# One more PE product for the attention's output bias, in place of GpSimd's addition to the rows of x

## The chip, the core and the metric

The kernel runs on one core of a Trainium2 chip. The metric is the device time of one execution in microseconds: before the change 1297.64, the median of 3 runs (1297.45 to 1297.73). The profile is one further execution, recorded by the hardware profiler.

## What is computed

Two layers of a gated cross-attention network on x of 4 x 1024 rows by 256 columns, with 77 context rows for each of the 4 batches. Each layer has an attention and a feed-forward: in layer 0 one with ternary weights and quantised rows, in layer 1 a mixture of 8 experts, two for each row. The attention, cut to what matters (16 heads of 16 columns):

```python
q = layernorm(x) @ Wq + bq;  k = ctx @ Wk + bk;  v = ctx @ Wv + bv
a = softmax(q @ k.T / 4, axis=-1) @ v          # per head
x = x + tanh(g_xattn[l]) * (a @ Wo + bo)       # l = 0, 1
```

The change is about `bo`, a row of 256 numbers for each layer.

## The kernel before

One program holds, in order, attention 0, the feed-forward of layer 0, attention 1, the router and dispatch of layer 1, and the experts. Every engine has its own program in the source (`block.tensor` is PE, `block.scalar` ACT, `block.vector` DVE, `block.gpsimd` GpSimd, which the profile calls POOL, `block.sync` SP); they wait for each other by semaphores alone. x stays in SBUF as the tile `X`, 128 partitions by 32 row tiles by 256 columns. Working tiles lie in `WE` and `area`, which is why the profile names those two; `ps` is PSUM, 8 banks.

Numbers that must be more exact than 16 bits are split into a high and a low 16-bit part, and products are made of hi x hi, hi x lo and lo x hi. The output weights `WO` are such a pair, scaled by 32 (`WS`).

An attention begins with a preparation (`prep`, DVE from L986, ACT from L761, PE from L355, GpSimd from L1533). DVE splits keys and values, then multiplies the bias row `bosr` with the gate (L999, result `gbo`) and signals `bq_ready`; ACT waits for that signal before its first copy of transposed rows (L817 of group 0). Then DVE makes the low parts of the query and output weights (L1002, twice, signal `wsplit`), for which PE waits before its first query products (L412 to L418). At the same time GpSimd multiplies the low keys with a mask (L1539, eight instructions), and DVE the high ones (L1007, four). The queries go from PE through ACT (L821) to DVE (L1049).

The rows of x are then worked off in 8 groups of 512 rows for each layer. A half (`half`) is the attention of one group; it has ten slots. In slot n PE makes scores (L489 to L492), ACT two exponentials of them (L798 and L801), DVE or GpSimd the low part of the result (DVE L1103 in slots 4, 6 and 8, GpSimd L1579 in the others), and PE the products with the values (L506). What else a half does lies in the slots that the table `SLOTS` gives: for the next group the transposes of x (L394), queries and maxima of scores (PE L438, DVE L1056 and, at the end, PE's transposes of the maxima, L447); for the group after next the layer norm (DVE L1029 to L1041, GpSimd L1546, L1547, and `x_lo`, L1551); for the group before, its output: GpSimd `c_lo` (L1555), PE's transposes, DVE `ctx_lo` (L1081), PE `project` in two parts (L472, twelve products each), and DVE `add_out` (L1087). A further job of GpSimd for the group before is `add_bias` (L1559, behind slot 5): it adds `gbo` to the group's 1024 numbers a partition of `X`. DVE's `add_out` waits for it by the semaphore `xb_ready`.

Halves 0 and 1 of a layer are written out, halves 2 to 5 are a loop of two rounds, halves 6 and 7 are written out again; half 6 has no norm of a later group, half 7 no next group. Half 0 of a layer has no output job. In layer 0, DVE also quantises feed-forward weights in halves 0 and 1, and makes the first batch's norm for the feed-forward in halves 6 and 7 (`front`, L1149 to L1160; GpSimd `scales`). Behind half 7 the output of group 7 follows alone, the tail.

```python
def add_bias(gi, i):
    xt = X[:, bass.ds(i * GT, GT), :]
    G.tensor_tensor(xt, xt, gbo.unsqueeze(1).to_broadcast([P, GT, D]), ALU.add).then_inc(sem("xb_ready"), 1)
```

## Time and profile before

| | |
|---|---|
| median of 3 runs | 1297.64 us |
| the profiled execution's own time | 1299.17 us |
| its span, first to last instruction | 1297.1 us |
| PE, busy | 1018.9 us (79%) |
| DVE, busy | 941.3 us (73%) |
| GpSimd (POOL), busy | 641.3 us (49%) |
| ACT, busy | 581.6 us (45%) |
| mean granted clock of PE | 0.873 |

How to read it: a row of a timeline gives the start in us from the span's start, the duration, the engine, the line of the kernel, the operation, the tiles written and read, the shapes, and how many instructions of the same form are merged; in brackets the idle time of the engine before it and what ended it. A row of groups has, behind the bar, the busy time in us with the mean in ns, and behind the next one the idle time before. The chain of waits is followed back from the last instruction, at each step to what released it; a row of it has start, duration, engine and line. Instructions of one engine overlap a little: the next one starts some 0.08 us before the recorded end of the one in front. A matmul's recorded duration is longer than the step from one to the next.

### The profile page before, as it was taken

How to read it: one execution, taken by the hardware profiler on the slowest of the kernel's cores; microseconds unless marked ns; L12 is line 12 of the kernel's file. 1: busy time of each engine (PE TensorE's matmuls, PEld its weight loads, DVE VectorE, ACT ScalarE, POOL GpSimd, SP SyncE). 2: the span in 40 equal slices, each digit the busy share in tenths (PEclk: the TensorE clock that was granted, in tenths of full speed). 3: DMA queues.
4: the chain of work that ended last, by engine and by line, in shares of the span. 5: the costliest groups of instructions: out<-in, count | busy, mean ns of one | idle time of the engine just before them, and what ended most of it. 6: DMA issues, size and time to landing. Idle time of an engine off the chain costs nothing.

```text
span 1297.1 us, 29724 instructions
## 1 busy us (share of the span) xinstructions
PE 1018.9 (79%) x9299; PEld 739.2 (57%) x9300; DVE 941.3 (73%) x2061; ACT 581.6 (45%) x995; POOL 641.3 (49%) x500
## 2 busy tenths in 40 slices
PE   6668899765655665898998432489999999999996
PEld 3335555442333442455555322368888888888886
DVE  4788887849888869688886598746666666666664
ACT  1435555427876983465556165022222333333321
POOL 4246566733654544566566455024455444445444
PEclk6789999977766887999999755589999999999998
DMA  8000000022111100000000186212222323323231
GB/s 264 1 1 2 2 1 0 1 69 84 39 44 49 49 1 1 1 2 2 1 0 2 41 262 215 57 34 48 45 41 45 49 44 47 47 41 49 43 48 17
DMA packets 49295, 57.99 MB, mean 45 GB/s; under 512 B 10643, under 2 KB 43797, under 8 KB 49109
## 3 DMA queue, kind: packets, MB, share of 16 engines
q0 software_dynamic: 15168, 19.50, 9.3%
q1 hardware_dynamic: 28692, 29.35, 7.2%
q10 hardware_dynamic: 5376, 8.39, 1.8%
q8 instruction: 34, 0.56, 0.2%
q14 instruction: 25, 0.20, 0.1%
HBM read 40.30 MB, written 18.74 MB: 46 GB/s over the span
## 4 chain that ended last, share of the span: by engine, by line
PE 52%; DVE 28%; issue 7%; ACT 6%; POOL 4%; DMA 2%; DVEq 1%; SPq 0%; POOLq 0%; ACTq 0%
PE ps L721 16%; PE ps L735 16%; DVE WE L1056 4%; DVE area L1103 4%; PE ps L438 2%; PE ps L506 2%; PE ps L489 2%; PE ps L492 1%; PE ps L491 1%; PE ps L490 1%; DVE WE L1039 1%; PE ps L709 1%; ACT WE L858 1%; PE ps L472 1%; DVE area L1320 1%
## 5 line engine op out<-in xcount | busy, mean ns | idle before, releaser
L946 ACT ACTIVATE X<-ps,b1t 128x256 f32<-128x256 f32 x312 | 131.0, 471 | 330.5 <-PE ps L721 330.5
L1673 POOL DMA_INDIRECT out<-area x78 | 129.9, 1665 | 204.7 <-DMA out<-area 111.3
L721 PE MATMUL ps<-area,WE 128*128 128x256 f16 x1872 | 216.5, 276 | 5.7 <-DVE area L1432 3.4
L735 PE MATMUL ps<-WE,X 128*128 x1872 | 210.6, 273 | 0.0
L721 PEld LDWEIGHTS ps<-area,WE 128*128 x1872 | 183.6, 99 | 35.4 <-issue 11.1
L1579 POOL TENSOR_TENSOR area<-WE,area 128x512 f16<-128x512 f32 (+1 forms) x112 | 139.1, 1249 | 114.3 <-ACT WE L801 114.2
L735 PEld LDWEIGHTS ps<-WE,X 128*128 128x128 f16 x1872 | 181.6, 98 | 20.3
L798 ACT ACTIVATE area<-ps 128x512 f16<-128x512 f32 (+1 forms) x160 | 95.9, 599 | 139.4 <-PE ps L492 137.3
L1056 DVE TENSOR_REDUCE WE<-ps 128x8 bf16<-128x616 f32 x128 | 101.1, 795 | 39.5 <-PE ps L438 38.9
L1665 POOL DMA_INDIRECT area<-rows,area x82 | 83.8, 1022 | 65.1 <-DVE area L1468 30.3
L1451 DVE TENSOR_TENSOR X<-X 128x512 f16<-128x512 f32 x156 | 108.4, 695 | 5.4
L506 PEld LDWEIGHTS ps<-WE,area 128*128 128x128 f16 (+1 forms) x1920 | 69.6, 97 | 60.4 <-DVE area L1103 28.4
L1447 DVE CAST X<-X 128x512 f16<-128x512 f32 x156 | 67.0, 430 | 50.5 <-ACT X L946 44.8
L506 PE MATMUL ps<-WE,area 128*128 128x51 f16 (+3 forms) x1920 | 78.5, 187 | 31.6 <-DVE area L1103 24.3
L801 ACT ACTIVATE WE<-ps 128x512 f32<-128x512 f32 (+1 forms) x160 | 95.4, 596 | 10.3 <-DVE area L1103 10.3
L1616 POOL TENSOR_TENSOR WE<-area,WE 128x1024 f32 (+1 forms) x32 | 70.0, 2192 | 27.8 <-ACT WE L909 27.8
L438 PE MATMUL ps<-WE 128*128 128x308 f16 (+1 forms) x256 | 59.9, 320 | 24.9 <-DVE WE L1056 19.9
L615 PE MATMUL ps<-k,WE 128*128 128x128 f16 x256 | 27.7, 274 | 56.0 <-ACT WE L865 53.7
L1461 DVE COPY area<-area 128x1 int32 (+1 forms) x78 | 12.0, 154 | 79.8 <-PE ps L735 73.0
L489 PE MATMUL ps<-WE 128*128 128x512 f16 (+1 forms) x160 | 63.6, 397 | 2.2 <-ACT WE L825 1.8
L1103 DVE TENSOR_TENSOR area<-WE,area 128x512 f16<-128x512 f32 (+1 forms) x48 | 60.5, 1260 | 4.5 <-ACT WE L801 4.4
L492 PE MATMUL ps<-WE,indt 128*128 128x512 bf16 (+1 forms) x160 | 63.1, 395 | 0.0
(220 smaller groups left out, 1973.7 us busy)
## 6 DMA issues: line engine op xcount, KB each, us to landing
area<-ew SPq DMA_DIRECT2D x16, 512.0 KB, 3.8
area<-ew ACTq DMA_DIRECT2D x16, 512.0 KB, 5.4
rows<-area SPq DMA_DIRECT2D x8, 512.0 KB, 3.1
out<-X SPq DMA_DIRECT2D x8, 512.0 KB, 6.0
X<-x SPq DMA_DIRECT2D x3, 1024.0 KB, 11.5
area<-fw SPq DMA_DIRECT2D x2, 1024.0 KB, 11.3
area<-rows,area POOLq DMA_INDIRECT x82, 2.8
out<-area POOLq DMA_INDIRECT x78, 3.8
```

The costliest lines, as they stand in the source:

```text
L489: T.matmul(o, KB[:, b, 0, g, cols], qT[:, par, 0, g, :], start=True, stop=False)
L506: last = T.matmul(o, PP[0:rows, (NSLOT * par + n) % NPB, a, t * P:(t + 1) * P], V[0:rows, b, n, w * 3 * VW:(w + 1) * 3 * VW], start=c == 0 ...
L721: last = T.matmul(ps[:, H1 + q, (m % 2) * ST:(m % 2 + 1) * ST], lw, xsT[:, par, w, c, :], start=n == 0, stop=n == 5)
L735: last = T.matmul(ps[:, YB2[s_], 0:D], hid[:, par, w, m * ST + s_ * P:m * ST + (s_ + 1) * P], rw, start=n == 0, stop=n == 3 * MC - 1)
L798: A.activation(PP[0:rows, (NSLOT * par + n) % NPB, 0, :], src, ACT.Exp, scale=HD ** -0.5 / WS)
L801: A.activation(PT[0:rows, n % 2, :], src, ACT.Exp, scale=HD ** -0.5 / WS).then_inc(sem("p_ready"), 1)
L946: last = A.activation(gel[:, q, v * ST:(v + 1) * ST], ps[:, 1 + q, v * ST:(v + 1) * ST], ACT.Gelu, bias=b1t[:, bass.ds(e * MC + 2 * q + v, ...
L1056: V_.tensor_reduce(mx[:, t, g * HG:(g + 1) * HG], ps[:, bank:bank + 2, 0:4 * NK].rearrange("p a (h k) -> p a h k", k=NK), AX.X, ALU.max, n ...
L1103: V_.tensor_tensor(PP[0:rows, buf, 1, :], PT[0:rows, n % 2, :], PP[0:rows, buf, 0, :], ALU.subtract).then_inc(sem("plo_dve"), 1)
L1451: V_.tensor_tensor(hid[:, par, 1, q * 512:(q + 1) * 512], gel[:, q, :], hid[:, par, 0, q * 512:(q + 1) * 512], ALU.subtract).then_inc(sem( ...
L1579: G.tensor_tensor(PP[0:rows, buf, 1, :], PT[0:rows, n % 2, :], PP[0:rows, buf, 0, :], ALU.subtract).then_inc(sem("plo_pool"), 1)
L1673: G.indirect_dma_start(out, bass.IndirectOffsetOnAxis(ap=scatter_now[:, par, s_:s_ + 1], axis=0), yb[:, par, s_, :], None, bounds_check=B ...
```

## The change

The bias leaves the rows of x. It is now a matrix `bo2` of 128 rows by 256 columns in 16 bits, whose first row is the high part of 32 `bo`, the second its low part, and all others zero. DVE makes it in the preparation: the high part, the low part, the low part masked to partition 1 (`row1`), and their sum with the high part masked to partition 0 (`row0`); a memset makes `ones16`, 128 x 128 ones. Each projection of 128 rows begins with one more product, of `ones16` with `bo2`, into the same accumulation; the gate and the scale then apply to it in `add_out` with the rest. GpSimd's `add_bias` and DVE's wait for it are gone. The two masks are two more columns of the constants.

```diff
--- before.py
+++ after.py
@@ -55,7 +55,7 @@
 
 
 C_MASKK, C_MASKV, C_ONE = 0, HG, HG + 6 * NC5
-C_CODE, C_IOTA, C_END = HG + 12 * NC5, HG + 12 * NC5 + NT, HG + 12 * NC5 + NT + P
+C_CODE, C_IOTA, C_END = HG + 12 * NC5, HG + 12 * NC5 + NT, HG + 12 * NC5 + NT + P + 2
 H_IDF, H_IDB, H_UP, H_ONES, H_END = 0, P, 2 * P, 3 * P, 4 * P
 
 
@@ -67,7 +67,7 @@
     "pe": {"xh": 0, "xl": 0, "q0": 1, "q1": 1, "max": (5, 6, 7, 8, 9, 10, 11, 12), "mt": 16, "ch": 10, "cl": 11, "p0": 14, "p1": 16},
     "act": {"x": 0, "q0": 2, "q1": 2, "c": 7, "mt": 9},
     "dve": {"x": 1, "q0": 3, "q1": 3, "max": (3, 3, 3, 4, 4, 5, 6, 7), "stats": 1, "attend": 4, "c": 6, "out": 9, "norm": 6},
-    "pool": {"c": 4, "rsqrt": 4, "bias": 5, "x": 7, "lo": (0, 1, 2, 3, 5, 7, 9)},
+    "pool": {"c": 4, "rsqrt": 4, "x": 7, "lo": (0, 1, 2, 3, 5, 7, 9)},
 }
 
 
@@ -144,6 +144,7 @@
         maskone = k32[:, C_ONE:C_ONE + 6 * NC5]
         code = k32[:, C_CODE:C_CODE + NT]
         iota = k32[:, C_IOTA:C_IOTA + P]
+        row0, row1 = k32[:, C_IOTA + P:C_IOTA + P + 1], k32[:, C_IOTA + P + 1:C_IOTA + P + 2]
         GA = [0, 1]
         GF = [2, 3]
         GX = [4, 5]
@@ -154,7 +155,8 @@
         V = ar.take([B, KC * NC5, 6 * VW], F16)
         WQ = ar.take([2, KC, D], F16)
         WO = ar.take([2, KC, D], F16)
-        gbo = ar.take([D])
+        bo2 = ar.take([D], F16)
+        ones16 = ar.take([P], F16)
         xn = ar.take([GT, D])
         stats = ar.take([TB, 6])
         mv = ar.take([TB, 2])
@@ -183,6 +185,7 @@
         bvr = pr.take([D], F32, 1)
         one1 = pr.take([P], F32, 1)
         bosr = pr.take([D])
+        bhi, blo = pr.take([D], F16), pr.take([D], F16)
 
 
         fr = Arena()
@@ -466,11 +469,12 @@
                     for v in range(2):
                         t = 2 * u + v
                         o = ps[:, WT + u, v * D:(v + 1) * D]
+                        T.matmul(o, ones16, bo2, start=True, stop=False)
                         n = 0
                         for a, w in ((0, 0), (0, 1), (1, 0)):
                             for c in range(KC):
                                 last = T.matmul(o, cT[:, a, c, t * P:(t + 1) * P], WO[:, w, c, :],
-                                                start=n == 0, stop=n == 5)
+                                                start=False, stop=n == 5)
                                 n += 1
                     last.then_inc(sem("o_ps"), 1)
                 return c_hi, c_lo, lambda: project(0), lambda: project(1)
@@ -996,7 +1000,11 @@
                     dve.wait_ge(sem("vhi_ready"), B * l + b + 1)
                     V_.tensor_tensor(vs[0:NK, b, 1, :], ps[0:NK, 4 + b, 0:D], vs[0:NK, b, 0, :], ALU.subtract).then_inc(sem("vlo_ready"), 1)
                 dve.wait_ge(sem("prep_in"), 16 * PREP_DMAS * (l + 1))
-                V_.tensor_scalar(gbo, bosr, gsc[:, GX[l]:GX[l] + 1], None, ALU.mult).then_inc(sem("bq_ready"), 1)
+                link(V_.tensor_scalar(bhi, bosr, WS, None, ALU.mult))
+                link(V_.scalar_tensor_tensor(blo, bosr, WS, bhi, ALU.mult, ALU.subtract))
+                link(V_.tensor_scalar(blo, blo, row1, None, ALU.mult))
+                V_.scalar_tensor_tensor(bo2, bhi, row0, blo, ALU.mult, ALU.add)
+                V_.memset(ones16, 1.0).then_inc(sem("bq_ready"), 1)
                 for n, (w, dst) in enumerate(((0, WQ), (3, WO))):
                     dve.wait_ge(sem("whi_ready"), 2 * l + n + 1)
                     V_.scalar_tensor_tensor(dst[:, 1, :, :], wraw[:, w, :, :], WS, dst[:, 0, :, :],
@@ -1082,7 +1090,6 @@
 
             def add_out(l, gi, i, u):
                 dve.wait_ge(sem("o_ps"), 2 * gi + u + 1)
-                dve.wait_ge(sem("xb_ready"), gi + 1)
                 xt = X[:, bass.ds(i * GT + 2 * u, 2), :]
                 V_.scalar_tensor_tensor(xt, ps[:, WT + u, :].rearrange("p (t d) -> p t d", t=2), gsc[:, GA[l]:GA[l] + 1], xt,
                                         ALU.mult, ALU.add).then_inc(sem("att_out"), 1)
@@ -1554,10 +1561,6 @@
                 hold(pool, "chi_ready", gi + 1)
                 G.tensor_tensor(cs[1], cx.rearrange("p t d -> p (t d)"), cs[0], ALU.subtract).then_inc(sem("clo_ready"), 1)
 
-            def add_bias(gi, i):
-                xt = X[:, bass.ds(i * GT, GT), :]
-                G.tensor_tensor(xt, xt, gbo.unsqueeze(1).to_broadcast([P, GT, D]), ALU.add).then_inc(sem("xb_ready"), 1)
-
             def scales(b):
                 hold(pool, "fvar_ready", b + 1)
                 var = fmv[:, :, 1]
@@ -1582,8 +1585,6 @@
                         c_lo(gi - 1)
                     if stats_next and n == at["rsqrt"]:
                         rsqrt(gi + 2)
-                    if back and n == at["bias"]:
-                        add_bias(gi - 1, i - 1)
                     if stats_next and n == at["x"]:
                         x_lo(gi + 2)
                     for job in (extra or {}).get((par, n), ()):
@@ -1605,7 +1606,6 @@
                 loop(1, B - 1, 2, lambda b: batch(l, b))
                 batch(l, B - 1, last=True)
                 c_lo(NG * (l + 1) - 1)
-                add_bias(NG * (l + 1) - 1, NG - 1)
 
             def weights_lo(e, ch):
 
@@ -1709,7 +1709,8 @@
             c32[:, C_ONE + 6 * c + j] = own
     ids = CODE0 + np.arange(NT) * P + p[:, None]
     c32[:, C_CODE:C_CODE + NT] = ids.astype(np.uint16).view(np.float16)
-    c32[:, C_IOTA:] = np.arange(P)
+    c32[:, C_IOTA:C_IOTA + P] = np.arange(P)
+    c32[:, C_IOTA + P], c32[:, C_IOTA + P + 1] = p == 0, p == 1
     one_f, one_b = 0x3C00, 0x3F80
     c16 = np.zeros((P, H_END), np.uint16)
     c16[:, H_IDF:H_IDF + P] = np.eye(P) * one_f
```

On DVE in the preparation, before (numbers left out; `area` and `WE` hold all tiles here, `k` the constants):

```order
L997 TENSOR_TENSOR WE<-ps,WE 77x256 x4
L999 TENSOR_SCALAR WE<-area,gsc 128x256
L1002 SCALAR_TENSOR_TENSOR WE<-WE 128x512 x2
L1045 COPY WE<-ps 128x1024
L1007 TENSOR_TENSOR WE<-WE,k 128x616 x4
```

and with the change:

```order
L1001 TENSOR_TENSOR WE<-ps,WE 77x256 x4
L1003 TENSOR_SCALAR area<-area 128x256
L1004 SCALAR_TENSOR_TENSOR area<-area 128x256
L1005 TENSOR_SCALAR area<-area,k 128x256
L1006 SCALAR_TENSOR_TENSOR WE<-area,k 128x256
L1007 MEMSET WE 128x128
L1010 SCALAR_TENSOR_TENSOR WE<-WE 128x512 x2
L1053 COPY WE<-ps 128x1024
L1015 TENSOR_TENSOR WE<-WE,k 128x616 x4
```

The one instruction in front of the split of the weights (L1002, now L1010) has become five.

On PE in a half of the attention, around the two projections, before:

```order
L472 MATMUL ps<-WE,area 128x256 x12
L506 MATMUL ps<-WE,area 128x51 x12
L447 MATMUL ps<-k,WE 128x128 x4
L472 MATMUL ps<-WE,area 128x256 x12
L506 MATMUL ps<-WE,area 128x51 x12
```

and with the change:

```order
L472 MATMUL ps<-WE 128x256
L476 MATMUL ps<-WE,area 128x256 x6
L472 MATMUL ps<-WE 128x256
L476 MATMUL ps<-WE,area 128x256 x6
L510 MATMUL ps<-WE,area 128x51 x12
L450 MATMUL ps<-k,WE 128x128 x4
L472 MATMUL ps<-WE 128x256
L476 MATMUL ps<-WE,area 128x256 x6
L472 MATMUL ps<-WE 128x256
L476 MATMUL ps<-WE,area 128x256 x6
L510 MATMUL ps<-WE,area 128x51 x12
```

Each projection has two products more (L472), and stands where it stood between the products with the values.

## Rows read from the trace of the kernel before

**Rows 1.** The page, the chain that ended last, shares by engine.

```profile
PE 52%; DVE 28%; issue 7%; ACT 6%; POOL 4%; DMA 2%; DVEq 1%; SPq 0%; POOLq 0%; ACTq 0%
```

**Rows 2.** Groups of GpSimd's instructions by line and form, the addition outside the loop.

```profile
L1559 POOL TENSOR_TENSOR X<-X,WE 128x1024 f32<-128x1024 f32 x8 | 19.7, 2459 | 0.0
```

**Rows 3.** Timeline of GpSimd in half 2 of layer 0.

```profile
129.15 2.35 POOL L1559 TENSOR_TENSOR X<-X,WE 128x1024 f32 x1
131.46 1.16 POOL L1579 TENSOR_TENSOR area<-WE,area 128x512 f16<-128x512 f32 x1
136.67 2.13 POOL L1551 TENSOR_TENSOR WE<-WE 128x1024 f16<-128x1024 f32 x1 [4.05 <-DVE WE L1041]
```

**Rows 4.** Timeline of DVE in the same half.

```profile
130.40 0.88 DVE L1071 TENSOR_TENSOR WE<-ps,WE 128x128 f32<-128x128 f32 x4
...
131.91 1.25 DVE L1103 TENSOR_TENSOR area<-WE,area 128x512 f16<-128x512 f32 x1
...
136.40 0.79 DVE L1056 TENSOR_REDUCE WE<-ps 128x8 bf16<-128x616 f32 x1
137.11 2.23 DVE L1103 TENSOR_TENSOR area<-WE,area 128x512 f16<-128x512 f32 x1
```

**Rows 5.** Timeline of ACT in the same half, slot 7's second exponential.

```profile
130.65 0.59 ACT L801 ACTIVATE WE<-ps 128x512 f32<-128x512 f32 x1
```

**Rows 6.** Timeline of DVE, two instructions with GpSimd idle.

```profile
265.36 0.68 DVE L1103 TENSOR_TENSOR area<-WE,area 128x512 f16<-128x512 f32 x1
...
288.52 0.35 DVE L1238 TENSOR_SCALAR WE<-WE,gsc 128x256 f32<-128x256 f32 x1
```

**Rows 7.** Chain of waits, half 6 of layer 1, the second projection.

```profile
700.79 1.31 PE ps L472 x12
```

**Rows 8.** Timeline of PE, layer 0's tail.

```profile
277.27 5.02 PE L472 MATMUL ps<-WE,area 128*128 128x256 f16 x24 [0.87 <-DVE area L1081]
```

**Rows 9.** Timeline of PE in halves 1 and 2 of layer 0.

```profile
113.27 0.48 PE L506 MATMUL ps<-WE,area 128*128 128x51 f16 x12 [0.33 <-DVE area L1103]
...
137.25 0.40 PE L447 MATMUL ps<-k,WE 128*128 128x128 bf16 x4
...
139.48 0.58 PE L506 MATMUL ps<-WE,area 128*128 x12 [0.52 <-DVE area L1103]
```

**Rows 10.** Timelines of GpSimd, DVE and PE, preparation of layer 0.

```profile
19.99 10.39 POOL L1539 TENSOR_TENSOR WE<-WE,k 128x616 f16<-128x616 f16 x8
...
25.26 0.80 DVE L999 TENSOR_SCALAR WE<-area,gsc 128x256 f32<-128x256 f32 x1
25.98 3.33 DVE L1002 SCALAR_TENSOR_TENSOR WE<-WE 128x512 f16<-128x512 f32 x2
...
29.37 0.61 PE L412 MATMUL ps<-WE 128*128 128x512 f16 x1 [2.06 <-DVE WE L1002]
```

**Rows 11.** Timelines of GpSimd, DVE, PE and ACT, preparation of layer 1.

```profile
490.38 12.06 POOL L1539 TENSOR_TENSOR WE<-WE,k 128x616 f16<-128x616 f16 x8
...
496.69 6.41 DVE L1007 TENSOR_TENSOR WE<-WE,k 128x616 f16<-128x616 f16 x4
503.02 1.40 DVE L1049 SCALAR_TENSOR_TENSOR WE<-ps,bcol,WE 128x512 f16<-128x512 f32 x2
...
496.22 0.39 PE L412 MATMUL ps<-WE 128*128 128x512 f16 x1 [2.82 <-DVE WE L1002]
...
500.71 0.69 ACT L821 ACTIVATE WE<-ps,bcol 128x512 f16<-128x512 f32 x1 [1.68 <-PE ps L418]
```

**Rows 12.** Timeline of all engines, half 7 of layer 0.

```profile
257.21 2.34 POOL L1559 TENSOR_TENSOR X<-X,WE 128x1024 f32<-128x1024 f32 x1
257.42 2.15 DVE L1157 SCALAR_TENSOR_TENSOR area<-area 128x8 f32<-128x8 f32 x1
```

**Rows 13.** Timelines of DVE and PE, half 7 of layer 1.

```profile
713.96 2.04 DVE L1103 TENSOR_TENSOR area<-WE,area 128x512 f16<-128x512 f32 x1
...
715.51 0.38 PE L492 MATMUL ps<-WE,indt 128*128 128x512 bf16 x1
```

## The prediction

> **What bounds the kernel now.** I read the chain of waits first, then the groups of the removed instruction's line, then the timelines of the stretches where the edited lines run. The chain is shared, PE 52% and DVE 28%, and GpSimd holds 4% of it [rows 1]; so what GpSimd loses counts only where another engine stood behind it. The removed addition runs 16 times, half of them outside the loop at 2.46 us [rows 2], the others at 2.35 [rows 3]; that is no gain yet.
>
> In a half of the attention loop the reader is to see DVE busy without a break towards its slot 8. Under the addition (129.15 to 131.50, [rows 3]) DVE works on `ps`, and its four L1071 products take 0.88 us [rows 4]: nothing waits. GpSimd's low part of slot 7 follows at 131.46, but its input comes from ACT at 131.24 [rows 5], so the addition delayed it by 0.2 us at most. DVE's slot 6 then stands behind that low part, 1.25 us in place of 0.68 for the same instruction alone [rows 4, 6], and slot 8 stands behind `x_lo` until 138.80, 2.23 us [rows 3, 4]. Both waits stay, since the instruction in front is not the addition. The two engines exclude each other where DVE reads SBUF in these forms, and every such wait lasts as long as what is left of one GpSimd instruction.
>
> **The change, part by part.**
>
> *The addition in the loop.* Slot 7's low part starts 0.22 us after ACT's end; the hand-over needs most of it (PE follows DVE's slot 8 at 139.48, 0.14 us behind its end; [rows 4, 9]). So 0 to 0.08 us a half is gained, over the ten halves that both project and search maxima (1 to 5 of each layer) 0 to 0.8; I take 0.2. DVE's dropped wait for `xb_ready` costs nothing: the addition ended at 131.50, DVE adds the projection after slot 8, at 139.34.
>
> *The 64 products.* Twelve products of 256 columns take 1.31 us at the fast clock [rows 7], 0.109 each; 24 took 5.02 us at the slow one in the tail, 0.209 each [rows 8]. A projection gets two, so +0.22 us, a half +0.44. In the loop the first projection's 0.22 is covered because PE must wait anyway for the last maximum, which DVE ends at 137.19, before the transposes at 137.25; the second's by the wait for DVE's slot 8, 0.52 us in this half and 0.33 in the tightest [rows 4, 9]. If that cover were gone, ten halves would lose 4.4 us. Behind the loop there are no more maxima for some of the time: in layer 1's half 6 the products are on the chain [rows 7], and I take half 7 of both layers likewise, +0.44 each. Half 6 of layer 0 I take as covered by DVE's extra work for the feed-forward (+0.4 if not). In the two tails the chain is the projection itself, 4 products at 0.209: +0.84 in each layer, half of that at the fast clock.
>
> *The bias rows.* DVE's L999 becomes four linked instructions and a memset, ahead of L1002, whose result PE needs for the first queries. In layer 0 L1002 ends at 29.31 and PE starts at 29.37; GpSimd meanwhile runs its eight key products back to back, 19.99 to 30.38, 1.30 us each, and is in the fifth when L999 is issued at 25.26 [rows 10]. The two L1002 take 3.33 us where they would need 0.60 each alone (0.68 less the 0.08 us by which neighbours overlap; [rows 6, 10]): each waits 1.07 us for one GpSimd instruction. I price the new ones likewise. The low row and the sum (each with two SBUF inputs, half as long as L1002): 0.32 + 1.07 = 1.39. The masked low row, a tensor_scalar: at most 0.35 alone [rows 6]; being 16-bit I take 0.2, + 1.07 = 1.27. The memset of 128 columns: at most half of 0.35, 0.17. The first one takes L999's place. Layer 0: only three GpSimd instructions are left, and the new ones use them up, so the two L1002 run free: 1.39 + 1.27 + 1.39 + 0.17 - 2 x 1.07 = +2.08 us for the queries. ACT's first copy waits for `bq_ready`, now behind the memset, but PE needs it only together with L1002, which is later still: nothing.
>
> The Trainium skill, "VectorE: DVE Perf Modes", the section with the perf-mode tier table, lets a 16-bit tensor_scalar in SBUF run at four elements a cycle. By an estimate from its 693 ns for 2048 elements the masked low row alone would take 0.23 us where I have 0.2, and the sum would change by under 0.1 us; no row of before has this form.
>
> Layer 1: GpSimd's eight run from 490.38 to 502.44, and six are left after the one that L999 waits for, so the two L1002 wait too: +1.39 + 1.27 + 1.39 = +4.05 for the first query (the memset reads no tensor and I take it as lying beside GpSimd, as the readers of `ps` do; if it waited as well, +1.1). But DVE wasn't waiting for the queries there. It left L1007 at 503.10, since those four were held up as well (6.41 us), and its second L1049 began 0.70 after the first, at 503.72, while ACT had had the second query ready at 501.40 [rows 11]. After: ACT ends at 501.40 + 4.05 = 505.45, so +1.73 us. On DVE alone the delay would be 4.05 less three waits that L1007 no longer has, 0.84: the lower bound. The upper one: the query products all at the slow clock, 12 x 0.42 = 5.0 us in place of 4.49 (496.22 to 500.71), so +0.5 in each layer.
>
> *Where the addition did hold DVE up.* In layer 0's last half DVE issues L1157, eight columns, at 257.42, 0.2 us behind the start of the addition; it ends at 259.57, with it [rows 12], and slot 4, PE and ACT follow it. Alone so small an instruction takes at most 0.2 us (the memset's bound), so 1.95 us come back. In layer 1's last half slot 6 stands behind the addition, 2.04 in place of 0.68 us, 1.36 gained on DVE; but PE's scores in front of the values start their last product at 715.51 and would let the values begin at some 715.7, against 716.0: 0.3 us [rows 13].
>
> *The sum.* Layer 0: 2.08 - 1.95 + 0.44 + 0.84 = +1.4. Layer 1: 1.73 + 0.44 + (0.44 - 0.3) + 0.84 = +3.1. Loop: -0.2. Together +4.3 us against the profiled execution's 1299.17 (span 1297.10): 1303.5 there; against the median of 1297.64, which is 1.5 lower, **1301.9 us**. Its own range is 1299.4 (tails at the fast clock -0.8, layer 1's whole 1.36, loop 0.8) to 1304.3 (slow queries +1.0, half of layer 0's return lost because another GpSimd instruction stands there +1.0, half 6 uncovered +0.4).
>
> **The rivals.**
>
> *The new DVE instructions stay together.* GpSimd gets the SBUF side only if it comes in between two linked instructions. If DVE keeps it from the first to the last, the cost is their own work, 0.32 + 0.2 + 0.32 + 0.17 = 1.0 in layer 0 in place of 2.1, and the lower bound of 0.84 in place of 1.7 in layer 1: 1301.9 - 2.0 = 1299.9, no change that can be told. Against it: the two L1002, with no link between them, were both held up [rows 10], as L1007's four were [rows 11]. It decides at the very first link.
>
> *The freed side of SBUF pays in every half.* If slot 7's low part gets done before DVE comes to slot 6 at 131.91, slot 6 takes 0.68 in place of 1.25, and ten halves give back 0.57 each: 1301.9 - 5.7 + 0.2 = 1296.4. It needs a start 0.7 us earlier, before 130.8. Against it: ACT ends the input at 131.24 [rows 5]; for it: 2.35 us fall out of an engine whose every instruction can block another. [...]
>
> *PE's products aren't covered.* If the values or the transposes in the loop follow each other on PE without the waits read above, 0.44 us go into ten halves: 1301.9 + 4.4 = 1306.3. For it: the tightest margin is 0.33 against 0.22; against it: both covers end on DVE, and the products don't feed them.
>
> **How the numbers follow.** What a measurement can tell from no change is 0.2%, 2.6 us: slower begins at 1300.2. The forecast has 0.60, of which 0.08 fall below that line; the instructions that stay together 0.17, all no change; the freed side 0.10, of which 0.06 are faster (with a smaller cost in the preparation it passes the line) and 0.04 no change; PE uncovered 0.13, slower. So faster 0.06, same 0.29, slower 0.65. The range, 1298.5 to 1305.0, takes in the forecast and the first rival with their bounds; left out are the freed side and most of the last, some 0.2.
>
> **What would show it.** In the new profile: the loop's halves keep their length to 0.1 us; the masked low row and the sum, in both preparations, last over 1 us each while GpSimd's key products run; the first query product starts about 2.1 us later in layer 0 and, measured from the preparation's start, 4 in layer 1; L1157 in layer 0's last half takes 0.2 us; 28 products in each tail. It would be wrong if the halves of the loop changed by 0.3 us or more, or if the new DVE instructions ran in under 0.4 us each.

## The result and the profile after

The changed kernel takes **1303.22 us** (median of 5 runs, 1302.28 to 1306.59) where the kernel before took 1297.64 (5 runs beside them, 1297.27 to 1299.46): a ratio of 1.0044, 95% interval 1.0029 to 1.0060, slower by 5.6 us. A second set gave 1302.98 against 1297.99, 1.0031 (1.0017 to 1.0046). The forecast was 1301.9 in a range of 1298.5 to 1305.0.

One execution against one other says little here: the profiled one of the changed kernel (1302.28, span 1300.1) is only 3.1 us above the profiled one of before. So both kernels were profiled twice, and the table gives, for each stage, the time between two landmarks read from the timelines of GpSimd and DVE. K is the start of GpSimd's first key product, q the start of the second low query half (L1049, now L1057), a2 the first addition of a projection in half 2, a5, a6 and a7 the second one in halves 5 to 7, e the end of the tail's last one.

| stage (us) | before | before, 2nd | after | after, 2nd | difference of means | forecast |
|---|---|---|---|---|---|---|
| start to K, layer 0 | 19.99 | 19.79 | 19.21 | 19.42 | -0.58 | 0 |
| K to a2: preparation | 119.27 | 118.01 | 120.91 | 121.87 | +2.75 | +2.08 |
| a2 to a5: loop | 79.21 | 79.20 | 79.13 | 79.13 | -0.08 | -0.1 |
| a5 to a6 | 29.59 | 29.59 | 30.12 | 30.52 | +0.73 | 0 |
| a6 to a7 | 22.37 | 22.37 | 21.07 | 21.61 | -1.03 | -1.95 + 0.44 |
| a7 to e: tail | 12.65 | 12.54 | 13.33 | 13.27 | +0.71 | +0.84 |
| e to K of layer 1: feed-forward | 207.30 | 207.44 | 207.00 | 207.22 | -0.26 | 0 |
| K to q: preparation, layer 1 | 13.30 | 13.30 | 15.31 | 15.17 | +1.94 | +1.73 |
| q to first addition of half 1 | 68.26 | 68.26 | 69.73 | 69.72 | +1.46 | 0 |
| from there to a5: loop | 105.33 | 105.34 | 105.31 | 105.23 | -0.07 | -0.1 |
| a5 to a7 | 43.12 | 43.12 | 43.65 | 43.65 | +0.53 | +0.44 + 0.44 - 0.3 |
| a7 to e: tail | 13.68 | 13.55 | 14.10 | 14.07 | +0.47 | +0.84 |
| e to the end: router, experts | 559.44 | 559.33 | 557.68 | 557.68 | -1.70 | 0 |
| sum | | | | | +4.9 | +4.3 |

The end is that of the last instruction that counts as busy. Start to K, the feed-forward and the last row hold no edit. The first two show what executions differ by of themselves; of the last row's 1.7 us, 1.2 are the same in both executions of either kernel (below, in the runs without the addition).

On the page of the changed kernel the chain is shared as it was [rows 1]:

```profile
PE 51%; DVE 27%; issue 8%; ACT 6%; POOL 4%; DMA 2%; DVEq 1%; another core or an unknown queue 0%; SPq 0%; POOLq 0%; ACTq 0%
```

Timelines of DVE, GpSimd and PE in the preparation of layer 0 of the changed kernel (start, length, engine, line, operation, out<-in, shapes, count, and in brackets the idle time ahead), and last the weight splits of its second execution:

```profile
23.16 0.94 DVE L1003 TENSOR_SCALAR area<-area 128x256 f16<-128x256 f32 x1
24.14 1.32 DVE L1004 SCALAR_TENSOR_TENSOR area<-area 128x256 f16<-128x256 f32 x1
25.49 1.12 DVE L1005 TENSOR_SCALAR area<-area,k 128x256 f16<-128x256 f16 x1
26.65 1.35 DVE L1006 SCALAR_TENSOR_TENSOR WE<-area,k 128x256 f16<-128x256 f16 x1
27.97 0.17 DVE L1007 MEMSET WE<- 128x128 f16 x1
28.06 2.16 DVE L1010 SCALAR_TENSOR_TENSOR WE<-WE 128x512 f16<-128x512 f32 x2
...
19.21 9.86 POOL L1546 TENSOR_TENSOR WE<-WE,k 128x616 f16<-128x616 f16 x8
...
30.27 0.61 PE L415 MATMUL ps<-WE 128*128 128x512 f16 x1 [5.07 <-DVE WE L1010]
```
```profile
29.45 1.22 DVE L1010 SCALAR_TENSOR_TENSOR WE<-WE 128x512 f16<-128x512 f32 x2
```

The reader is to see that the three new instructions last 1.1 to 1.35 us each, and that the memset, with nothing to read, lasts 0.17 beside GpSimd. The two weight splits (L1010) take 2.16 us here, since one of them still meets a GpSimd product; in the second execution, where DVE comes to them later, they take 1.22, as the forecast had it. PE's first query product stood 9.38 us behind GpSimd's first key product before [rows 10], and stands 11.06 behind it now. In layer 1, where GpSimd has more of its eight products left, both weight splits are held up:

```profile
495.85 1.34 DVE L1006 SCALAR_TENSOR_TENSOR WE<-area,k 128x256 f16<-128x256 f16 x1
497.17 0.17 DVE L1007 MEMSET WE<- 128x128 f16 x1
497.26 3.19 DVE L1010 SCALAR_TENSOR_TENSOR WE<-WE 128x512 f16<-128x512 f32 x2
...
506.08 0.75 DVE L1057 SCALAR_TENSOR_TENSOR WE<-ps,bcol,WE 128x512 f16<-128x512 f32 x1 [1.12 <-ACT WE L825]
...
490.77 10.75 POOL L1546 TENSOR_TENSOR WE<-WE,k 128x616 f16<-128x616 f16 x8
...
500.50 0.61 PE L415 MATMUL ps<-WE 128*128 128x512 f16 x1 [6.71 <-DVE WE L1010]
```

First key product to first query product: 5.84 us before [rows 11], 9.73 now, in both executions of either kernel. DVE then waits 1.12 us for ACT's second query half, where before it came to it late.

DVE in layer 0's last half, the instruction that took 2.15 us beside the addition [rows 12]:

```profile
259.16 0.17 DVE L1164 SCALAR_TENSOR_TENSOR area<-area 128x8 f32<-128x8 f32 x1
```

PE behind the second projection in halves 2 and 3 of layer 0 (L510 is the values' line), and in layer 0's tail:

```profile
140.34 0.58 PE L510 MATMUL ps<-WE,area 128*128 x12 [0.30 <-DVE area L1110]
...
166.44 0.48 PE L510 MATMUL ps<-WE,area 128*128 x12 [0.22 <-DVE area L1110]
...
276.86 0.37 PE L472 MATMUL ps<-WE 128*128 128x256 f16 x1 [0.88 <-DVE area L1089]
277.03 1.48 PE L476 MATMUL ps<-WE,area 128*128 128x256 f16 x6
```

In half 2 the wait for slot 8 has shrunk from 0.52 [rows 9] to 0.30, by the price of two products; the loop keeps its length. In the tail PE's wait for the low part is as long as before (0.88 us, 0.87 in [rows 8]), and the products come on top.

### The profile page after: what moved, and what is told of

It is laid out like the page before. It is cut to its first block, busy times and chain, and to the rows that moved or that the text cites. A ratio compares the mean times of both kernels' runs of the same rounds, so it can differ in the third digit from the quotient of the medians.

```text
span 1300.1 us, 29745 instructions
## 1 busy us (share of the span) xinstructions
PE 1014.8 (78%) x9303; PEld 743.0 (57%) x9364; DVE 938.9 (72%) x2069; ACT 581.4 (45%) x995; POOL 606.4 (47%) x484
## 4 chain that ended last, share of the span: by engine, by line
PE 51%; DVE 27%; issue 8%; ACT 6%; POOL 4%; DMA 2%; DVEq 1%; another core or an unknown queue 0%; SPq 0%; POOLq 0%; ACTq 0%
PE ps L725 16%; PE ps L739 15%; DVE WE L1064 4%; DVE area L1110 4%; PE ps L441 2%; PE ps L510 2%; PE ps L493 2%; PE ps L494 1%; PE ps L495 1%; DVE WE L1047 1%; PE ps L713 1%; ACT WE L862 1%; PE ps L476 1%; PE ps L496 1%; ACT WE L864 1%
## 5 line engine op out<-in xcount | busy, mean ns | idle before, releaser
L1673 POOL DMA_INDIRECT out<-area x78 | 133.6, 1712 | 200.8 <-DMA out<-area 114.8
L510 PE MATMUL ps<-WE,area 128*128 128x51 f16 (+3 forms) x1920 | 78.6, 187 | 31.2 <-DVE area L1110 21.5
L510 PEld LDWEIGHTS ps<-WE,area 128*128 128x128 f16 (+1 forms) x1920 | 69.6, 97 | 58.1 <-DVE area L1110 26.0
L493 PE MATMUL ps<-WE 128*128 128x512 f16 (+1 forms) x160 | 64.0, 400 | 2.6 <-ACT WE L829 1.8
L494 PE MATMUL ps<-WE 128*128 128x512 f16 (+1 forms) x160 | 63.2, 395 | 0.0
L495 PE MATMUL ps<-WE 128*128 128x512 f16 (+1 forms) x160 | 63.0, 394 | 0.0
```

The lines of the kernel that those rows point to most:

```text
L493: T.matmul(o, KB[:, b, 0, g, cols], qT[:, par, 0, g, :], start=True, stop=False)
L510: last = T.matmul(o, PP[0:rows, (NSLOT * par + n) % NPB, a, t * P:(t + 1) * P], V[0:rows, b, n, w * 3 * VW:(w + 1) * 3 * VW], start=c == 0 ...
L1673: G.indirect_dma_start(out, bass.IndirectOffsetOnAxis(ap=scatter_now[:, par, s_:s_ + 1], axis=0), yb[:, par, s_, :], None, bounds_check=B ...
```

## The experiments

Eleven runs were made, in three groups, each beside runs of the kernel before on the same chip (its medians there: 1297.99, 1298.15 and 1298.10). Each line of the table is to be compared with its own group; a difference between kernels of two groups is rougher.

| run | median us | ratio to before, 95% |
|---|---|---|
| changed kernel again | 1302.98 | 1.0031 (1.0017 to 1.0046) |
| no addition | 1292.64 | 0.9959 (0.9942 to 0.9975) |
| build without products | 1299.26 | 1.0010 (1.0001 to 1.0019) |
| keys wait for the build | 1302.65 (one run) | |
| kernel before again | 1298.32 | 0.9999 (0.9987 to 1.0010) |
| no addition, again | 1293.52 | 0.9970 (0.9958 to 0.9982) |
| build on GpSimd | 1298.54 | 1.0006 (0.9992 to 1.0019) |
| build in DVE's gap | 1298.39 | 1.0001 (0.9988 to 1.0013) |
| products twice | 1305.28 | 1.0062 (1.0048 to 1.0076) |
| build on GpSimd, hoisted | 1296.35 | 0.9988 (0.9978 to 0.9998) |
| the same, output weights later | 1296.28 | 0.9986 (0.9977 to 0.9995) |

**The changed kernel again.** No edit.

> The changed kernel as it is, on the chip of the next three runs, so that they can be compared with it. Theory (the sum of the prediction): 2 to 8 us slower than the kernel before, some 5 likely. Rival (the two profiled executions differ by only 3.1 us, so part of the medians' 5.6 us is the choice of runs): 2 to 3 us.

Measured: 5.0 us over before. The 3.1 us between the first two profiled executions were chance; the second pair is 6.7 apart (spans of 1302.1 and 1295.4).

**The addition taken away.** In the kernel before:

```diff
-                dve.wait_ge(sem("xb_ready"), gi + 1)
...
-                    if back and n == at["bias"]:
-                        add_bias(gi - 1, i - 1)
...
-                add_bias(NG * (l + 1) - 1, NG - 1)
```

> The kernel before without GpSimd's addition and without the wait for it; nothing takes its place, so the output bias is left out of the computation. It prices what the removal alone gives back. Theory: 1.95 us in layer 0's last half, where the eight-column instruction stood behind the addition, 0.3 in layer 1's last half, 0.2 in the loop: 2.4 us faster than before. Rival 1, the freed side of SBUF pays in every half: another 5.7 us, some 8 faster. Rival 2, the addition cost nothing anywhere: within 0.5 us of before. In the profile: the eight-column instruction takes 0.2 us by the theory, 2.15 by rival 2.

> The kernel before without GpSimd's addition, once more; the output bias is left out. The first set gave 5.4 us (interval 3.2 to 7.5) in place of 2.4, while the halves that the addition stood in gave 2.0 and 0.34 in the profile; its profiled execution had the first value products at the full clock, so that the preparation ended 4 us early. Theory: 2.0 and 0.3 us again in the last halves, loop within 0.1, and the rest lies in stages without an edit and goes with the clock; time 2 to 5 us under the kernel before. Rival: something lasting beyond those halves, found in the same stage of both executions.

Measured: 5.4 and then 4.6 us faster. The forecast 2.4 lies outside the first set's interval (3.2 to 7.5 us) and at the very edge of the second's (2.3 to 5.5), so the removal gave back more than the theory has. The profiles do hold the theory's part: from a6 to a7 of layer 0 both executions take 20.4 us in place of 22.37 (-2.0), with L1157 (now L1156) at 0.17 us; in layer 1's last two halves -0.34; and the loop keeps its length. What lies beyond that is in no half of the loop: DVE's slot 6 in half 2 takes 1.21 us without the addition (1.25 with it, [rows 4]), so the freed side pays nothing there. Both executions gain another 0.7 to 0.8 in layer 0's tail, where the 24 products meet the faster clock sooner (4.26 and 4.18 us in place of 5.02, [rows 8]). DVE in the second execution:

```profile
130.12 1.21 DVE L1102 TENSOR_TENSOR area<-WE,area 128x512 f16<-128x512 f32 x1
...
255.56 0.17 DVE L1156 SCALAR_TENSOR_TENSOR area<-area 128x8 f32<-128x8 f32 x1
```

A further 1.2 us lie in the router, and there the rival (something lasting in one stage of both executions) is right. DVE and GpSimd in the router's first rows, before and then in the changed kernel:

```profile
747.41 1.06 DVE L1311 TENSOR_SCALAR area<-X,area 128x256 f32 x3 [0.27 <-issue]
748.99 2.37 DVE L1318 CAST area<-area 128x1024 f16<-128x1024 f32 x1
...
748.69 4.65 POOL L1616 TENSOR_TENSOR WE<-area,WE 128x1024 f32 x2 [2.46 <-ACT WE L909]
```
```profile
753.47 0.68 DVE L1325 CAST area<-area 128x1024 f16<-128x1024 f32 x1
...
753.53 5.67 POOL L1616 TENSOR_TENSOR WE<-area,WE 128x1024 f32 x2 [2.47 <-ACT WE L913]
```

In both executions of the kernel before, DVE stands idle for 0.27 us ahead of the cast, comes to it 0.30 us behind GpSimd's product, and the cast takes 2.37 us. In all eleven executions of the other kernels, every one of them without the addition and without DVE's wait for it, the idle time is missing, DVE is 0.06 us ahead, the cast takes 0.68, and some 20 us later the router is 1.0 to 1.4 us earlier. Why DVE stands idle there isn't shown. What is left of the gain differs between the two executions or is small.

**The build alone.** In the changed kernel:

```diff
-                        T.matmul(o, ones16, bo2, start=True, stop=False)
...
-                                                start=False, stop=n == 5)
+                                                start=n == 0, stop=n == 5)
```

> The changed kernel with VectorE's build of the two bias rows, but without the 64 products that would use them; the bias is left out of the computation. Against the run without the addition it prices the build, and the changed kernel against it prices the products. Theory: the build costs 3.8 us (2.08 in layer 0, 1.73 in layer 1) and the products 2.2 to 3.0 (two tails at 0.84 with the slow clock or 0.44 with the fast one, the last halves 0.44 each), so this run lies 1.4 us above the kernel before and some 3 below the changed one. Rival 1, the build is cheap (1.8 us or less): this run is 0.6 us below before, and the products cost over 5. Rival 2, the products are not covered in the loop: they cost 7 us, and this run lies 2 us below before, so that build and removal together give time back.

Measured: 1.3 us over before, where 1.4 was expected, but by misses that cancel: the removal gives back more (above), and against the two runs without the addition the build costs 5.7 to 6.6 us in place of 3.8. In the profile, against the second execution without the addition, K to a2 is 121.17 against 117.97 us (+3.2) and K to q of layer 1 14.84 against 13.31 (+1.5). The products cost 1302.98 - 1299.26 = 3.7 us by the medians, where 2.2 to 3.0 were expected.

**The keys wait.** In the changed kernel's `prep`, GpSimd:

```diff
+                pool.wait_ge(sem("bq_ready"), l + 1)
                 for b in range(B):
                     pool.wait_ge(sem("klo_ready"), KC * (l + 1))
```

> The changed kernel with one wait more: in both preparations GpSimd begins its eight key products only when VectorE has built the bias rows. Nothing is left out. It shows whether it is GpSimd's products that make the build's instructions long. Theory: the low row and the sum then take 0.3 to 0.4 us each in place of 1.32 and 1.35, the masked low row at most 0.3 in place of 1.12, in both layers. Rival (the forms themselves, or the links between them, are slow): they stay above 1 us. The whole time says little here, since the keys start later and then stand beside the weight splits.

DVE and GpSimd in layer 0's preparation, and DVE in layer 1's:

```profile
24.06 0.28 DVE L1003 TENSOR_SCALAR area<-area 128x256 f16<-128x256 f32 x1
24.38 0.42 DVE L1004 SCALAR_TENSOR_TENSOR area<-area 128x256 f16<-128x256 f32 x1
24.84 0.29 DVE L1005 TENSOR_SCALAR area<-area,k 128x256 f16<-128x256 f16 x1
25.16 0.48 DVE L1006 SCALAR_TENSOR_TENSOR WE<-area,k 128x256 f16<-128x256 f16 x1
...
25.86 11.27 POOL L1547 TENSOR_TENSOR WE<-WE,k 128x616 f16<-128x616 f16 x7 [5.94 <-DVE WE L1007]
...
494.10 0.42 DVE L1004 SCALAR_TENSOR_TENSOR area<-area 128x256 f16<-128x256 f32 x1
494.56 0.28 DVE L1005 TENSOR_SCALAR area<-area,k 128x256 f16<-128x256 f16 x1
494.88 0.48 DVE L1006 SCALAR_TENSOR_TENSOR WE<-area,k 128x256 f16<-128x256 f16 x1
```

The same instructions with the same links take 0.42, 0.29 and 0.48 us without GpSimd beside them; the links are innocent. (The low row and the sum are above the 0.3 to 0.4 expected.) So GpSimd adds 0.90, 0.83 and 0.87 to them. The time stays where it was: GpSimd now begins its keys later, and DVE's own four key products take 6.41 us beside them (28.46 to 34.87) where they took 2.91 in the changed kernel (30.74 to 33.65).

**The kernel before again.** No edit.

> The kernel before, once more, for a second profiled execution and for the spread between two sets of runs of one kernel: within 1 us of the other set. Two readings are tried on its profile. Theory: layer 1's first half has no slow stretch of the clock some 24 us after the clock came back in the preparation (in the kernel before there was none, in the three kernels with the build on VectorE ahead of the queries there was one each time, and 1.3 to 1.5 us were lost with it). Rival: that stretch comes and goes by itself, and is as likely here.

The median is 0.2 us from that of the runs beside it. No slow stretch of the clock in layer 1's first half in this second execution either, but the theory falls by the second run without the addition. Windows of PE (us, busy time and matmuls, granted clock, DMA share, GB/s), of the changed kernel, then of the kernel before without the addition (its second execution), then of the kernel before:

```profile
545.00:550.00 5.00, 2.57 (x34) 0.91 0.00 0
550.00:555.00 5.00, 4.76 (x50) 0.75 0.00 0
```
```profile
540.00:545.00 5.00, 2.84 (x25) 0.76 0.01 3
545.00:550.00 5.00, 4.65 (x53) 0.90 0.00 0
```
```profile
545.00:550.00 5.00, 3.65 (x41) 1.00 0.01 3
550.00:555.00 5.00, 4.65 (x47) 1.00 0.00 0
```

The clock falls to its lower level for a while in half 0 of the second, which has no build; in the 5 us before, PE had been busy for 3.7, no less than in the other two (3.5). The same program's first execution has no such stretch, and takes 68.28 us from q to the first addition of half 1 where the second takes 69.66. So the stretch comes and goes with one program, and costs 1.4 us when it comes. Over all thirteen profiled executions it came in eight, among them three more (the keys that wait, the build in DVE's gap, and the output weights later) in which DVE builds nothing beside GpSimd's keys.

**The build moved away, twice.** GpSimd builds the rows behind its keys (six instructions, the first two shown; L1003 to L1006 go):

```diff
                 last.then_inc(sem("kb_ready"), 1)
+                pool.wait_ge(sem("v_ready"), KC * B * l + 1)
+                pool.wait_ge(sem("prep_in"), 16 * PREP_DMAS * (l + 1))
+                link(G.tensor_scalar(bosr, bosr, WS, None, ALU.mult))
+                link(G.tensor_copy(bhi, bosr))
...
+                G.tensor_tensor(bo2, bhi, blo, ALU.add).then_inc(sem("bo_ready"), 1)
```

> The changed kernel with the bias rows built by GpSimd (six instructions) behind its key products and behind VectorE's first masked values, so that VectorE reads PSUM and at most one tile of SBUF meanwhile; PE waits for them once ahead of the first half. Nothing is left out. Theory: the build's whole price goes (3.9 us of queries in layer 1, which end as 2.0 on VectorE and a further 1.4 in a slow stretch of the clock; 1.3 to 1.9 in layer 0), so 4 to 5.5 us under the changed kernel: 1297 to 1299, level with the kernel before. Rival 1, the price is only the 2.0 + 1.5 read on VectorE and the slow stretch comes all the same: 3.5 less, 1299.5. Rival 2, GpSimd's six instructions hold up VectorE or the next statistics: little or nothing gained, 1302 to 1304.

Or DVE builds them, between its two low query halves:

```diff
                 q_lo(NG * l, 0, 0)
+                link(V_.tensor_scalar(bhi, bosr, WS, None, ALU.mult))
+                link(V_.scalar_tensor_tensor(blo, bosr, WS, bhi, ALU.mult, ALU.subtract))
+                link(V_.tensor_scalar(blo, blo, row1, None, ALU.mult))
+                V_.scalar_tensor_tensor(bo2, bhi, row0, blo, ALU.mult, ALU.add).then_inc(sem("bo_ready"), 1)
                 q_lo(NG * l, 0, 1)
```

> The changed kernel with VectorE's four build instructions moved behind its first low query half, into the 0.9 to 1.1 us in which it waits for ScalarE's second half; GpSimd's key products are over by then. Nothing is left out. Theory: the four take 0.3, 0.45, 0.3 and 0.5 us there (1.3 together with their links' gaps) in place of 4.9, of which 0 to 0.4 us is not covered in each layer: 4 to 5 us under the changed kernel, 1297.5 to 1299.5. Rival: the weight splits and keys that they made room for wait for GpSimd all the same and end as late as in the changed kernel: under 1.5 us gained, 1301 to 1303.

Measured: 1298.54 and 1298.39, some 4.5 us under the changed kernel (which ran in another group) and level with the kernel before. The theory of both holds. GpSimd's six in layer 1 (kernel with the build on GpSimd), then DVE's four in layer 0 (kernel with the build in the gap):

```profile
502.72 0.88 POOL L1549 TENSOR_SCALAR area<-area 128x256 f32<-128x256 f32 x1 [1.13 <-DVE WE L1029]
...
506.28 0.67 POOL L1554 TENSOR_TENSOR WE<-area 128x256 f16<-128x256 f16 x1
517.95 0.23 POOL L1558 TENSOR_SCALAR WE<-WE 128x4 f32<-128x4 f32 x1 [11.00 <-DVE WE L1037]
```
```profile
33.37 0.28 DVE L1019 TENSOR_SCALAR area<-area 128x256 f16<-128x256 f32 x1
33.68 0.42 DVE L1020 SCALAR_TENSOR_TENSOR area<-area 128x256 f16<-128x256 f32 x1
34.14 0.29 DVE L1021 TENSOR_SCALAR area<-area,k 128x256 f16<-128x256 f16 x1
34.46 0.48 DVE L1022 SCALAR_TENSOR_TENSOR WE<-area,k 128x256 f16<-128x256 f16 x1
34.86 0.74 DVE L1058 SCALAR_TENSOR_TENSOR WE<-ps,bcol,WE 128x512 f16<-128x512 f32 x1
```

GpSimd has 11 us to spare behind its six. On DVE the four end without a wait behind them, so ACT's second half is ready by then and little of them sticks out: in layer 1 the second query half starts 13.94 us behind K, against 13.30 before and 15.31 in the changed kernel.

**The products twice.**

```diff
                         T.matmul(o, ones16, bo2, start=True, stop=False)
+                        T.matmul(o, ones16, bo2, start=False, stop=False)
```

> The changed kernel with every one of the 64 bias products issued twice in a row, so that the bias is added twice over: 64 more of them, 0.22 us a projection and 0.44 a half. It prices the products again, and shows how near the loop's cover is to its end: in the changed kernel PE still waits 0.22 to 0.30 us for VectorE's slot 8 behind the second projection. Theory: the loop's halves keep their length within 0.05 us, and the products cost once more what they cost in layer 1's half 6, half 7 and tail (0.44 + 0.1 + 0.43) and in layer 0's half 7 and tail (0.44 + 0.4 to 0.8): 1.8 to 2.2 us over the changed kernel. Rival: the cover is used up or the first projection's is, so that ten halves lose 0.2 to 0.44 each: 4 to 6.5 us over it.

Measured: 1305.28, 2.1 to 2.3 us over the changed kernel's medians (taken in other sets, so this is rough). In the profile the loop is the same to 0.05 us a half (a2 to a5 79.21 against 79.13; in layer 1 105.43 against 105.31 and 105.23), while layer 1's a5 to a7 is 44.53 against 43.65: +0.88, 0.44 each for halves 6 and 7. In layer 0, a5 to a6 is 29.60, as with no products at all, but a6 to a7 is 21.96 against 21.07: +0.89, where 0.44 was expected. PE in half 2:

```profile
140.15 0.27 PE L472 MATMUL ps<-WE 128*128 128x256 f16 x1
140.26 0.27 PE L473 MATMUL ps<-WE 128*128 128x256 f16 x1
140.37 0.82 PE L477 MATMUL ps<-WE,area 128*128 128x256 f16 x6
141.06 0.58 PE L511 MATMUL ps<-WE,area 128*128 x12
```

No idle time stands ahead of the values any more: in this half the cover of the second projection is used up, yet the loop loses nothing. That a third set would be on the chain is likely, but was not run.

**A version below both.** On top of the build on GpSimd, `project` starts the bank with its two bias products and the products of the high part, and waits for the low part only behind them:

```diff
                     pe.wait_ge(sem("cThi_ready"), gi + 1)
-                    pe.wait_ge(sem("cTlo_ready"), gi + 1)
+                    if u:
+                        pe.wait_ge(sem("cTlo_ready"), gi + 1)
...
                     for a, w in ((0, 0), (0, 1), (1, 0)):
+                        if a:
+                            pe.wait_ge(sem("cTlo_ready"), gi + 1)
```

> The kernel with the build on GpSimd, and in the first projection of every half the two bias products and the eight products that need only the context's high part ahead of the wait for the low part. Nothing is left out. In a tail PE waits 0.88 us there for VectorE's copy of the low part. Theory: both tails give back up to 0.9 us, the loop nothing (there the low part is long ready); 1 to 1.8 us under the build on GpSimd, 1297 or so. Rival: the second projection and VectorE's addition end the tail anyway, so at most 0.2 us in each.

Measured: 1296.35, 2.2 us under the build on GpSimd and 1.7 under the kernel before, with an interval of 0.3 to 2.9 us: a small gain, though under the 0.2% that the forecast called a difference. PE in layer 0's tail, hoisted, then with the build on GpSimd alone:

```profile
275.23 0.62 PE L397 MATMUL ps<-k,area 128*128 128x128 f16 x8 [1.58 <-POOL area L1568]
275.68 0.38 PE L471 MATMUL ps<-WE 128*128 128x256 f16 x2
275.90 2.60 PE L478 MATMUL ps<-WE,area 128*128 128x256 f16 x12
```
```profile
274.59 0.37 PE L472 MATMUL ps<-WE 128*128 128x256 f16 x1 [0.88 <-DVE area L1086]
```

The 0.88 us of waiting are filled. (From a7 to e layer 0's tail takes 11.07 us in place of 13.26; part of that is the clock, which rises within it. The kernel with the build in the gap has the same mean clock there, 0.85, and takes 11.75, so some 0.7 us are the edit's.)

One more step moved the split of the output weights behind the queries' first half:

```diff
-                for n, (w, dst) in enumerate(((0, WQ), (3, WO))):
...
+                weight_lo(0, 0, WQ)
                 x_lo(NG * l)
...
                 q_lo(NG * l, 0, 0)
+                weight_lo(1, 3, WO)
                 q_lo(NG * l, 0, 1)
```

> The same with one step more: the split of the output weights, which stands before the first queries on VectorE and is not needed until the first projection, moved into the 0.9 us in which VectorE waits for ScalarE's second query half. Nothing is left out. Theory: one instruction that GpSimd held up (1.3 to 1.6 us) leaves the way of the queries, so each preparation ends about 1 us earlier: 2 us under the hoisted kernel, 1295 or so, and 2 to 3 under the kernel before. Rival: VectorE's four key products take its place behind GpSimd's, and the second query half ends as late as it did: no difference to the hoisted kernel beyond 1 us.

Measured: 1296.28, no difference to the hoisted kernel. The rival holds: in layer 1 the first query product starts 3.81 us behind K in place of 4.62, but the second low query half only 0.66 earlier (11.41 against 12.07), since DVE's four key products take 6.20 us behind GpSimd's:

```profile
493.13 6.20 DVE L1016 TENSOR_TENSOR WE<-WE,k 128x616 f16<-128x616 f16 x4
```

## Why the forecast held, and where its terms were off

**What bounds the kernel** was read rightly: the addition lay beside other work in the loop, and what counts is the preparation and the ends of the layers. The loop's term (-0.2) measured -0.15 over both layers; the runs without the addition show the same, -0.1 to -0.2.

**The bias rows** were the dearest part, as forecast, and by the forecast's mechanism: each new DVE instruction waits its turn against GpSimd (the run in which the keys wait). The rival that they stay together falls at the first link. The price of each held: 1.32, 1.12 and 1.35 against 1.39, 1.27 and 1.39, though made up otherwise, own work 0.42, 0.29, 0.48 (I had 0.32, 0.2, 0.32) and waits of some 0.87 (I had 1.07). By the Trainium skill, "VectorE: DVE Perf Modes", the masked low row was estimated at 0.23 us from its perf-mode tier table; it measured 0.28 to 0.29, no less than the same operation from 32-bit input (L1003, 0.28), and the measurement decides. The Trainium skill, "SBUF — State Buffer", section "Who interferes with whom", says that a DVE instruction with two SBUF inputs contends with a GpSimd instruction that reads SBUF, and that DVE also contends with GpSimd in the modes that use both of its ports, which `tensor_scalar` can enter. The trace agrees: the forms with two SBUF inputs (0.42 and 0.48 us alone, 1.32 and 1.35 beside GpSimd) and the two tensor_scalars with one (0.28 and 0.29 alone, 0.94 and 1.12 beside it) were all held up, and the memset, which reads nothing, took 0.17. That the two tensor_scalars ran in such a mode is not shown.

The least certain term is layer 0's +2.08. It took the number of GpSimd products that are left from one execution. DVE's last value split stands 3.5 to 4.9 us behind GpSimd's first key product in the executions of the two kernels; where it came at 3.6, one weight split still waited (2.16 us for the two, against 1.22 at 4.9). The query products start 9.38 and 8.19 us behind the first key product before, 11.06 and 11.30 after: +2.4 on the mean, and +2.75 by the first addition of half 2. But that stage differs by itself: with that split 3.2 to 4.9 us behind K, it takes 118.0 to 120.4 us in six executions without the bias rows' build there, and 120.9 to 121.9 in four with it, +2.3 on the mean. So the term is short by 0.2 to 0.7, which these runs don't tell from chance. Layer 1 starts from the same place in every execution: first query +3.89 (forecast 4.05), second query half +1.94 (1.73), with DVE waiting for ACT as the forecast had it. Together the build cost 4.2 to 4.7 us in place of 3.8; moving it away gave some 4.5 back.

**What the addition held up**: -1.95 and -0.3 forecast, -2.0 and -0.34 measured without it. The forecast had nothing for the router, where every kernel without the addition is some 1.2 us earlier.

**The products**: covered in the loop and in layer 0's half 6, on the chain in layer 1's halves 6 and 7 (0.44 each, shown by doubling), in layer 0's half 7 and in the tails. Layer 0's half 7 was mis-sized: a6 to a7 takes 20.38 us without addition and products and 21.07 with the products, +0.69 in place of 0.44, and doubling them adds 0.89. Layer 0's tail is +0.71 (forecast 0.84), layer 1's +0.47, since PE's clock rises in it. The rival of uncovered products falls: 0.22 to 0.30 us of waiting are left, and even twice the products leave the loop's length as it is.

**Not in the forecast** are the stages that moved by the clock. From a5 to a6 of layer 0 the changed kernel takes 0.5 and 0.9 us more; the granted clock of 232 to 246 us is 0.76 in its two executions and 0.88 in the two of before. With products but without the early build (the build in DVE's gap) that stage is 29.60 us and the clock 0.88 again, and with early build and the products twice it is 29.60 too; with the build alone it is 30.23, and with the build on GpSimd 30.47. So it comes in four of thirteen executions, and goes with neither. In layer 1, 1.46 us are lost in the slow stretch of half 0, which came in both executions of the changed kernel, in neither of before, and in one of two without the addition. Against these, the router and experts gave 1.7 back, 1.2 of it as above. The forecast of +4.3 against 4.9 in the table is thus closer than its terms, and in part by luck: the build short by 0.4 to 0.9, the products of half 7 by 0.25, the tails 0.5 too dear, the router left out and the clock on both sides.

**Left open:** what makes layer 1's slow stretch come (a longer preparation isn't needed: in the kernel with the output weights later the second query half starts 11.4 us behind K, against 13.3 before, and the stretch came); why the build and the products cost 1 us or more beyond the stages' sums when they are priced by medians; why DVE stands idle in the router of the kernel before; and what the rest of the router and experts differs by: they take 559.3 to 559.7 us in three of thirteen profiled executions (both of before, and the one with the build on GpSimd, which has the early router and loses its time later) and 557.0 to 557.9 in the ten others.

## What to carry to other kernels

A removal on an engine off the chain is worth only what it held up: of 16 additions of 2.4 us, two paid by the stages they stood in, 2.3 us together, and the measured gain of some 5 us without them lay half elsewhere. Where two engines exclude each other, 0.3 us can decide which goes first, in a stage that the edit doesn't touch; so the whole program's stages are to be compared, not only the edited ones. Small set-up work on DVE is priced by GpSimd's neighbouring instructions, not by its own length; look for the place where GpSimd is done or the other operand is in PSUM, and move it there before judging the change (here some 4.5 us of 5). And where a step is priced by how many instructions another engine has left, read that count in more than one execution.

## What was not expected of the hardware

- One program's executions differ by a slow stretch of the clock that comes or not, 1.4 us in one place, and by some 5 us in the first preparation: its last value split started at 19.33 to 24.92 us in thirteen executions in which nothing ahead of it was edited. Five runs of the changed kernel span 4.3 us, and one profile against one other gave anything from 3.1 to 6.7 us for the same change.
- A chain of linked DVE instructions takes turns with GpSimd's back-to-back products, but each turn cost DVE 0.83 to 0.90 us where a whole GpSimd product takes 1.2 to 1.5 (9.86 to 12.06 us for eight): by these numbers what is waited for is the rest of one, and GpSimd itself gets slower by DVE's turns (12.06 us beside the longer instructions, 10.75 beside the shorter).
